# Expert slots of 128 rows worked in pairs, with both expert numbers read by one TensorE instruction

## The edit

Slots have 128 rows, and a step of the loop works on two of them, which may belong to two experts. There are (6250 + 8 * 127) // 128 = 56 slots, 28 steps and 14 turns. A step still has 256 rows; the up matmuls, the Gelus and the splits are done for each half with its own expert, and in the down matmuls each half takes its own weights. TensorE reads both expert numbers of a step by one instruction without bounds check: for slot pair n ahead of its transposes, and for pair n-1 again ahead of its down part.

```diff
-SLOT_ROWS = 256
+SLOT_ROWS = 128
+PAIR = 2 * SLOT_ROWS
...
-    NB = ST // U
+    PT = ST // 2
+    NB = PT // U
...
-                    e = act.value_load(exp_i[0:1, ds(n, 1)], min_val=0, max_val=E - 1)
+                    es = [act.value_load(exp_i[0:1, ds(n * 2 + h, 1)], min_val=0, max_val=E - 1) for h in range(2)]
...
-                        act.activation(HF[:, c * SLOT_ROWS:(c + 1) * SLOT_ROWS], PH[:, c * SLOT_ROWS:(c + 1) * SLOT_ROWS],
-                                       ACT.Gelu, bias=params[:, ds(e * KH + c, 1)],
-                                       scale=sc1[:, ds(e, 1)]).then_inc(s_gelu, 1)
+                        for h in range(2):
+                            r = slice(c * PAIR + h * SLOT_ROWS, c * PAIR + (h + 1) * SLOT_ROWS)
+                            last = act.activation(HF[:, r], PH[:, r], ACT.Gelu, bias=params[:, ds(es[h] * KH + c, 1)],
+                                                  scale=sc1[:, ds(es[h], 1)])
+                        last.then_inc(s_gelu, 1)
...
-                    q = 0
-                    for k in range(KD):
-                        for w, v in ((W1hi, 0), (W1hi, 1), (W1lo, 0)):
-                            last = pe.matmul(PH[:, c * SLOT_ROWS:(c + 1) * SLOT_ROWS],
-                                             w[:, ds(e, 1), k, c * P:(c + 1) * P].rearrange("p a h -> p (a h)"),
-                                             XT16[i][:, v, k, :], start=(q == 0), stop=(q == 3 * KD - 1))
-                            q += 1
+                    for h in range(2):
+                        q = 0
+                        for k in range(KD):
+                            for w, v in ((W1hi, 0), (W1hi, 1), (W1lo, 0)):
+                                last = pe.matmul(PH[:, c * PAIR + h * SLOT_ROWS:c * PAIR + (h + 1) * SLOT_ROWS],
+                                                 w[:, ds(es[h], 1), k, c * P:(c + 1) * P].rearrange("p a h -> p (a h)"),
+                                                 XT16[i][:, v, k, h * SLOT_ROWS:(h + 1) * SLOT_ROWS],
+                                                 start=(q == 0), stop=(q == 3 * KD - 1))
+                                q += 1
...
-                                last = pe.matmul(PA[h][:, 0:D], hv[:, c * SLOT_ROWS + h * P:c * SLOT_ROWS + (h + 1) * P],
-                                                 w[:, ds(e, 1), c, :].rearrange("p a d -> p (a d)"),
+                                last = pe.matmul(PA[h][:, 0:D], hv[:, c * PAIR + h * P:c * PAIR + (h + 1) * P],
+                                                 w[:, ds(es[h], 1), c, :].rearrange("p a d -> p (a d)"),
...
-            def expert(n):
-                return pe.value_load(exp_i[0:1, ds(n, 1)], min_val=0, max_val=E - 1)
+            def experts(n):
+                return nc.values_load_multi_w_load_instructions(
+                    exp_i[0:1, ds(n * 2, 2)], engines={mybir.EngineType.PE}, min_val=0, max_val=E - 1,
+                    skip_runtime_bounds_check_because="clamped to this range where they are made")[1]
 
             def turn(b, first, last):
-                before = None if first else expert(b * U - 1)
-                es = [expert(b * U + i) for i in range(U)]
                 for i in range(U):
                     n = b * U + i
+                    es = experts(n)
                     if not (last and i == U - 1):
                         tokens_T(n + 1, b if i < U - 1 else b + 1, 1 - i, False)
-                    up(n, es[i], i, first and i == 0)
+                    up(n, es, i, first and i == 0)
                     if i or not first:
-                        down(n - 1, es[i - 1] if i else before, first)
+                        down(n - 1, experts(n - 1), first)
...
-                dve.tensor_scalar(HHI[:, c0:c1], HF[:, c0:c1], shs[:, ds(e, 1)], None, ALU.mult).then_inc(s_hs, 1)
-                dve.wait_ge(s_hs, n * 4 + (2 * half + 1))
-                dve.scalar_tensor_tensor(out=HLO[:, c0:c1], in0=HF[:, c0:c1], scalar=shs[:, ds(e, 1)],
-                                         in1=HHI[:, c0:c1], op0=ALU.mult, op1=ALU.subtract).then_inc(s_hs, 1)
+                for h in range(2):
+                    dve.tensor_scalar(quarter(HHI, half, h), quarter(HF, half, h), shs[:, ds(es[h], 1)], None,
+                                      ALU.mult).then_inc(s_hs, 1)
+                for h in range(2):
+                    dve.wait_ge(s_hs, n * 8 + (4 * half + h + 1))
+                    dve.scalar_tensor_tensor(out=quarter(HLO, half, h), in0=quarter(HF, half, h),
+                                             scalar=shs[:, ds(es[h], 1)], in1=quarter(HHI, half, h),
+                                             op0=ALU.mult, op1=ALU.subtract).then_inc(s_hs, 1)
...
-                before, ea, eb = (expert(b * U + d) for d in (-1, 0, 1))
+                before, ea, eb = (experts(b * U + d) for d in (-1, 0, 1))
```

More of the change, by code:

```diff
@@ L50, in build_gnn_moe @@
     assert KD == 2 and ET * P >= EDGES and FULL == ROWS - 1 and 0 < TAIL <= 4 * P and ROWS <= P
-    assert ST % U == 0 and NPAD % CH == 0 and (LOW + HIGH) * ET <= 4 * EW - 2 * KD * D and NPAD < 2 ** 15
-    assert 2 * LOW == P and SLOT_ROWS == 2 * P
+    assert PT % U == 0 and ST % 2 == 0 and NPAD % CH == 0 and (LOW + HIGH) * ET <= 4 * EW - 2 * KD * D and NPAD < 2 ** 15
+    assert 2 * LOW == P and SLOT_ROWS == P
     CB1, CG = 0, E * KH
@@ L506, in turn @@
                     else:
-                        scatter_y(n, b, i, n + ST + 1, first)
+                        scatter_y(n, b, i, n + PT + 1, first)
             for n in range(3):
@@ L663, in turn @@
                         if c % 4 == 0 and not (first and i == 0):
-                            act.wait_ge(s_hs, n * 4 + (c // 2 - 2))
-                        act.activation(HF[:, c * SLOT_ROWS:(c + 1) * SLOT_ROWS], PH[:, c * SLOT_ROWS:(c + 1) * SLOT_ROWS],
-                                       ACT.Gelu, bias=params[:, ds(e * KH + c, 1)],
-                                       scale=sc1[:, ds(e, 1)]).then_inc(s_gelu, 1)
+                            act.wait_ge(s_hs, n * 8 + (c - 4))
+                        for h in range(2):
[3 more added lines that the diff above has]
+                        last.then_inc(s_gelu, 1)
             turn(0, True)
@@ L890, in tokens_T, with up @@
                     for q in range(4):
-                        last = pe.transpose(P16[:, q * SLOT_ROWS + h * P:q * SLOT_ROWS + (h + 1) * P],
+                        last = pe.transpose(P16[:, q * PAIR + h * P:q * PAIR + (h + 1) * P],
                                             XGr[2 * i + h][:, q * P:(q + 1) * P], ident16[:])
                 last.then_inc(s_xgT, 1)
-            def up(n, e, i, first):
+            def up(n, es, i, first):
                 pe.wait_ge(s_xt, n + 1)
@@ L899, in up, with down @@
                         pe.wait_ge(s_gelu, (n - 1) * KH + (c + 2))
-                    q = 0
-                    for k in range(KD):
-                        for w, v in ((W1hi, 0), (W1hi, 1), (W1lo, 0)):
-                            last = pe.matmul(PH[:, c * SLOT_ROWS:(c + 1) * SLOT_ROWS],
-                                             w[:, ds(e, 1), k, c * P:(c + 1) * P].rearrange("p a h -> p (a h)"),
-                                             XT16[i][:, v, k, :], start=(q == 0), stop=(q == 3 * KD - 1))
-                            q += 1
+                    for h in range(2):
[7 more added lines that the diff above has]
+                                q += 1
                     if c % 2 == 1:
                         last.then_inc(s_h1, 1)
-            def down(n, e, first):
+            def down(n, es, first):
                 if not first:
@@ L913, in down @@
                 for half in range(2):
-                    pe.wait_ge(s_hs, n * 4 + 2 * (half + 1))
+                    pe.wait_ge(s_hs, n * 8 + 4 * (half + 1))
                     for c in range(half * KH // 2, (half + 1) * KH // 2):
@@ L941, in _ @@
             turn(NB - 1, False, True)
-            down(ST - 1, expert(ST - 1), False)
+            down(PT - 1, experts(PT - 1), False)
         @block.vector
@@ L1398, in _, with experts, result @@
             dve.wait_ge(s_routed, 1)
-            def expert(n):
-                return dve.value_load(exp_i[0:1, ds(n, 1)], min_val=0, max_val=E - 1)
-            def result(n, e, b, i, first):
+            def experts(n):
+                return [dve.value_load(exp_i[0:1, ds(n * 2 + h, 1)], min_val=0, max_val=E - 1) for h in range(2)]
+            def result(n, es, b, i, first):
                 for h in range(2):
@@ L1409, in result, with quarter, split @@
                         dve.wait_ge(s_sc[j], b * 16)
-                    dve.scalar_tensor_tensor(out=Y[j], in0=PA[h][:, 0:D], scalar=sc2[:, ds(e, 1)],
-                                             in1=b2bc[:, ds(e, 1), :].rearrange("p a d -> p (a d)"),
+                    dve.scalar_tensor_tensor(out=Y[j], in0=PA[h][:, 0:D], scalar=sc2[:, ds(es[h], 1)],
```

(25 more changed lines are left out.)

## What the kernel has to compute

```python
logits = xt @ Wr + br                      # (3125, 8)
top_p, top_idx = jax.lax.top_k(probs, 2)
weights = top_p / top_p.sum(axis=-1, keepdims=True)
xn = (xt - mu) * jax.lax.rsqrt(var + LN_EPS)
xe = xn[None] * ln_g[:, None, :] + ln_b[:, None, :]
h = jax.nn.gelu(jnp.einsum('end,edh->enh', xe, W1) + b1[:, None, :], approximate=False)
y = jnp.einsum('enh,ehd->end', h, W2) + b2[:, None, :]
out = (weights[:, :, None] * sel).sum(axis=1)     # sel: y of the two chosen experts
```

## The kernel as it stood

| | |
|---|---|
| median of 3 runs | 1272.8 us (1271.77 to 1273.54) |
| span of the profiled execution | 1268.3 us |
| TensorE matmul busy | 758.3 us (60%) |
| VectorE busy | 649.2 us (51%) |
| GpSimd busy | 614.2 us (48%) |
| ScalarE busy | 329.2 us (26%) |

### One profiled run, no edit

How to read it: one execution, slowest core, us unless ns; L and a number is a source line. 1 busy time by engine, 2 the same in 40 slices (tenths; PEclk the granted TensorE clock), 3 DMA queues, 4 the chain that set the end, 5 groups by cost and what they waited for, 6 DMA issues and landing times.

```text
span 1268.3 us, 24440 instructions
## 1 busy us (share of the span) xinstructions
PE 758.3 (60%) x6252; PEld 589.9 (47%) x6253; DVE 649.2 (51%) x1807; ACT 329.2 (26%) x581; POOL 614.2 (48%) x671
## 2 busy tenths in 40 slices
PE   0398655565555323232323848329999999999960
PEld 0396533332233211212212417217888888888850
DVE  2914545555455655555555776743444434434437
ACT  0004511111111000000001675204444444344410
POOL 2500077777777777777777400162433443334320
PEclk9999966667666555555555855559999999999995
DMA  4002554444444444444444142001111111111117
GB/s 131 2 1 71 167 211 136 134 136 135 130 136 133 136 135 134 134 135 133 136 132 127 34 135 78 26 18 33 44 47 41 50 50 41 43 48 48 43 54 275
DMA packets 65965, 121.59 MB, mean 96 GB/s; under 512 B 11111, under 2 KB 42507, under 8 KB 65678
## 3 DMA queue, kind: packets, MB, share of 16 engines
q0 software_dynamic: 26112, 71.34, 18.7%
q1 hardware_dynamic: 39658, 49.82, 11.7%
q10 hardware_dynamic: 164, 0.05, 0.0%
HBM read 99.73 MB, written 21.43 MB: 96 GB/s over the span
## 4 chain that ended last, share of the span: by engine, by line
PE 44%; DMA 26%; DVE 11%; issue 11%; POOL 4%; DVEq 2%; ACT 1%; SPq 1%; POOLq 0%; ACTq 0%
DMA R<-message_table,idx_ring 20%; PE ph L903 13%; PE pa L918 13%; PE ph L701 4%; PE pa L752 2%; PE ph L787 2%; PE ph L752 2%; DVE WALL L995 2%; PE ph L776 2%; POOL R L465 2%; DMA xnT_table<-R 1%; DMA A<-in_src 1%; PE pb L859 1%; PE p L891 1%; POOL R L421 1%
## 5 line engine op out<-in xcount | busy, mean ns | idle before, releaser
L421 POOL DMA_INDIRECT R<-message_table,idx_ring x416 | 411.6, 989 | 233.6 <-issue 208.1
L665 ACT ACTIVATE A<-ph,params,small 128x256 f32<-128x256 f32 x256 | 130.5, 560 | 200.0 <-PE ph L903 131.7
L903 PE MATMUL ph<-A,WALL 128*128 128x256 f16 x1536 | 175.7, 275 | 0.0
L918 PE MATMUL pa<-WALL,A 128*128 x1536 | 172.9, 273 | 1.3 <-DVE R L1410 1.3
L752 PE MATMUL pa<-nst,R 128*128 128x64 f16 x896 | 75.7, 227 | 151.4 <-DMA R<-message_table,idx_ring 74.7
L495 POOL DMA_INDIRECT expert_rows<-R,route x64 | 65.5, 1024 | 206.2 <-DVE R L1410 194.5
L918 PEld LDWEIGHTS pa<-WALL,A 128*128 128x128 f16 x1536 | 150.1, 98 | 19.0 <-issue 1.6
L903 PEld LDWEIGHTS ph<-A,WALL 128*128 x1536 | 150.5, 99 | 18.1
L752 PE MATMUL ph<-nst,R 128*128 128x64 f16 x768 | 66.5, 225 | 151.1 <-DMA R<-message_table,idx_ring 113.3
L1419 DVE TENSOR_SCALAR A<-A,small 128x1024 f16<-128x1024 f32 x64 | 47.9, 748 | 201.9 <-PE pa L918 184.4
L752 PEld LDWEIGHTS pa<-nst,R 128*128 128x128 f16 x896 | 51.3, 114 | 185.0 <-issue 79.0
(11 more groups left out here) (256 smaller groups left out, 995.9 us busy)
## 6 DMA issues: line engine op xcount, KB each, us to landing
S<-in_L_ffn_W SPq DMA_DIRECT2D x16, 1024.0 KB, 5.5
R<-message_table,idx_ring POOLq DMA_INDIRECT x416, 2.7
B<-in_x SPq DMA_DIRECT2D x8, 768.0 KB, 10.7
A<-expert_rows SPq DMA_DIRECT2D x6, 1024.0 KB, 8.4
xnT_table<-R SPq DMA_DIRECT2D x25, 128.0 KB, 2.2
message_table<-R SPq DMA_DIRECT2D x25, 128.0 KB, 1.7
B<-xnT_table SPq DMA_DIRECT2D x1, 3200.0 KB, 11.0
token_table<-R SPq DMA_DIRECT2D x25, 128.0 KB, 1.7
```

Source lines behind the costliest of these rows:

```text
L421: pool.indirect_dma_start(out=RS[:, j, :].bitcast(F16), out_offset=None, in_=t_dram[:, :], in_offset=bass.IndirectOffsetOnAxis(ap=idx_ring ...
L665: act.activation(HF[:, c * SLOT_ROWS:(c + 1) * SLOT_ROWS], PH[:, c * SLOT_ROWS:(c + 1) * SLOT_ROWS], ACT.Gelu, bias=params[:, ds(e * KH + ...
L903: last = pe.matmul(PH[:, c * SLOT_ROWS:(c + 1) * SLOT_ROWS], w[:, ds(e, 1), k, c * P:(c + 1) * P].rearrange("p a h -> p (a h)"), XT16[i][: ...
L918: last = pe.matmul(PA[h][:, 0:D], hv[:, c * SLOT_ROWS + h * P:c * SLOT_ROWS + (h + 1) * P], w[:, ds(e, 1), c, :].rearrange("p a d -> p (a ...
```

## Forecast, written ahead of the run

TensorE's matmuls were taken to set the pace in the expert loop. From 1272.8 us, less 45.9 for two turns and 1 for routing tables, plus 4 for up and 8 for number loads, it forecast 1238 us, between 1225 and 1262.

## Timing with the edit

Run time went up by 3.2%.

The kernel became slower: 1313.24 us (median of 4 runs, 1312.12 to 1314.15) beside 1272.28 us before, a ratio of 1.032 (95% interval 1.0306 to 1.0335). The loop has 28 steps in place of 32, but a step grew by more than that saved. Of the page after, the first lines give the span and the engines' busy time.

What follows compares the result with a forecast made beforehand.

Steps and rivals of the forecast that it cites:

- up stays at 5.4 us: Up matmuls on TensorE: 96 half-width pairs of load and matmul per step, at 56 ns each, take 5.4 us.
- The term put at 4 us: Added time in the up part: 28 steps x 0.14 us for half-width matmuls, each with its own load.
- The way to a slower kernel that the prediction named: Up loads with register addresses: at 75 ns a pair, up takes 7.2 us, kernel near 1289 us; slower given 0.12.
- Four steps fewer save two turns of 22.96 us, 45.9 us: Expert loop: 56 slots instead of 64 make 28 steps instead of 32, saving 45.9 us, all on the path.
- The number reads cost up to 0.4 us more per step, 8 us of the sum: TensorE's expert number loads, four per turn, two in mid-step: 0.4 us more per step, 11 us, 8 after hiding.
- the prediction's sum: Whole kernel: 1272.8 - 45.9 - 1 + 4 + 8 = 1238 us.
- ScalarE does not take over: ScalarE per step: sixteen half-width Gelus at 560 ns plus the 1022 ns copy fill 10.0 of about 11.5 us.

## Review

### Why the prediction was wrong

**The main cause.** The kernel is slower because the change doubles the register instructions with which TensorE's queue makes weight addresses from an expert number. The up part of a step has 64 in place of 32 and the down part 32 in place of 16. In the trace they come 124 ns apart, so 64 take 7.9 us, more than the 5.36 us in which the array works off the 96 matmuls. With half of those in up gone (the second half of the rows at a fixed address, all else as in the change) the kernel took 1215.8 us, and with all of those in up gone 1214.7 us, against 1313.2 us. The loss of 97.5 us is more than the gain of 56 us that the change would have brought.

**The step that failed: up stays at 5.4 us.** The prediction took the price of the 96 half-width matmuls from the transposes, where eight matmuls with their own loads took 0.45 us, 56 ns a pair. The transposes have fixed addresses and the weights of up have not. The array does hold 56 ns a pair: the kernel before with its up matmuls split in two took 5.36 us for them and 1276.6 us in all, 5 us more than the 1271.2 us of the kernel before in the same series. But the queue that feeds it did not: up took 7.83 and 8.12 us, 82 to 85 ns a pair. The term put at 4 us was 28 x (7.98 - 5.24) = 77 us.

**The way to a slower kernel that the prediction named.** "It ends slower if a load whose address hangs on a register cannot be issued every 56 ns", given 12 in 100 and priced at 75 ns a pair. This is what happened, in a sharper form: it is not each such load that is slow, but the number of instructions that make the addresses that is too large. The kernel before already had one for every 1.5 matmuls in up, and there they were hidden: 32 x 124 ns = 4.0 us under 5.24 us of matmuls. The change left the matmul columns of a step as they were and doubled the addresses. In the old kernel with an own address for every one of the 48 wide matmuls (48 in place of 32), the first up of a turn of two steps went from 5.24 to 6.11 us and the kernel from 1272.0 to 1289.0 us, with slots and widths as before.

**Four steps fewer save two turns of 22.96 us, 45.9 us.** Right: the variants of the change with at most 32 register instructions per up ran 56 us faster than the kernel before. 45.9 us are the two turns, and 14 x (22.96 - 22.33) = 8.8 us come from a shorter turn (22.33 us in the variant with half of the addresses of up fixed), in which the stop for the expert numbers no longer shows. Some 2 us are not assigned.

**The number reads cost up to 0.4 us more per step, 8 us of the sum.** The form of this term was wrong. A stop of 0.62 to 0.77 us did appear between up and down, but only because the queue was late already. With both reads moved to the head of the step the stop moved there and the time stayed (1311.9 us). With 32 register instructions per up or none the reads stayed in mid-step and no stop was left. The read is hidden while the queue is ahead of the array and shows when it is behind. Its price was taken from reads of a single number, 0.30 us each in the kernel before; the new instruction, which reads two, takes 0.55 us.

**The sum with what was measured.** In a turn of the changed kernel the two stops (0.77 + 0.62 us), the longer down parts (0.51), the old stop that is gone (0.94) and the transposes (0.04 less) come to 0.92 us more, 14 x 0.92 = 13 us in place of the 8. With 77 us for up in place of 4 the prediction's sum gives 1316 us; measured were 1313.

**"ScalarE does not take over."** Right: a half-width Gelu took 457 ns, so sixteen and the copy fill 8.3 us of a 14.7 us step.

### What to carry to other kernels

In this kernel TensorE had two speeds, 56 ns a pair for its array and 124 ns for each address that its queue made at run time, and in up the slower one set the time. Before work is cut into more pieces with addresses of their own, count the register instructions of each part of a step (the profile lists them under the line, on the engine's queue) and set them, at the pace that the trace shows, beside the array's time for the same part. A count over the whole step is not enough: the old kernel with 48 addresses per up and 16 per down had 128 in a turn, 15.9 us of the 22.96, and still lost 17 us, because the queue was only 0.3 us ahead of the array at the first up of a turn and 1.4 us at the second. A price for a piece has to come from rows whose addresses are made in the same way. Whether both experts' weights can be reached with fewer address instructions, which by these runs should keep the 56 us, was not tried.

### What the runs showed of the hardware

- A register instruction is 46 ns long in the trace, but the next load on TensorE's queue starts 95 ns after it, and the next register instruction 124 ns after it in a packed stretch, whether one or two pairs of load and matmul lie between. In the up and down parts of all seven traces no two came closer, but for two pairs at 123 ns. Its duration in a row is not its price; why the price is 124 ns stays open.
- This price hides up to the array's own time: 32 of them beside 96 matmuls of 128 columns took 5.36 us, as with none; 64 took about 8.0.
- A read of two expert numbers into registers took 0.55 us (535 to 556 ns) in the changed kernel, and about as much, 0.56 us in the median (539 to 690 ns), with fixed addresses in up, where it showed as no stop at all.
